# Slot weighing on GpSimd between the gathers, with host-packed weights and conv work moved forward

**Profile.** How to read it: one execution, slowest core, us unless ns; L and a number is a source line. 1 busy time by engine, 2 the same in 40 slices (tenths; PEclk the granted TensorE clock), 3 DMA queues, 4 the chain that set the end, 5 groups by cost and what they waited for, 6 DMA issues and landing times.

```text
span 532.4 us, 4006 instructions
## 1 busy us (share of the span) xinstructions
PE 236.4 (44%) x1067; PEld 136.4 (26%) x1067; DVE 386.4 (73%) x970; ACT 152.3 (29%) x302; POOL 286.7 (54%) x289
## 2 busy tenths in 40 slices
PE   0000029949996844790565660083065004991000
PEld 0000013427884513330112210062043003761000
DVE  5866997275568799899999999914930389207997
ACT  0382352414421112360999990000000000001100
POOL 9958823950001000177777777776777717770091
PEclk9999999978997565696678675555555555555555
DMA  8990001000000000000000000000321111000002
GB/s 248 203 164 2 0 1 59 1 1 0 1 1 1 1 0 0 33 11 10 10 10 12 11 10 9 11 11 9 109 12 10 10 50 22 10 10 4 0 0 79
DMA packets 28699, 15.24 MB, mean 29 GB/s; under 512 B 24020, under 2 KB 27172, under 8 KB 28164
## 3 DMA queue, kind: packets, MB, share of 16 engines
q1 hardware_dynamic: 20836, 12.03, 8.9%
q0 software_dynamic: 6608, 2.82, 5.3%
q10 hardware_dynamic: 1232, 0.13, 0.3%
HBM read 10.97 MB, written 4.00 MB: 28 GB/s over the span
## 4 chain that ended last, share of the span: by engine, by line
POOL 29%; DVE 13%; issue 10%; PE 8%; DMA 1%; POOLq 0%; ACT 0%; DVEq 0%
POOL stage_c L553 29%; PE bank L967 6%; DVE xin L1753 2%; DVE stage_b L1749 2%; DVE stage_a L1467 2%; PE bank L934 1%; PE bank L801 1%; DVE stage_c L1508 1%; DMA stage_c<-node_rows,senti 1%; DVE xn L1314 0%; DVE stage_a L1694 0%; DVE stage_a L1322 0%; DVE cand L1190 0%; DVE rows L1325 0%; POOLq L558 0%
## 5 line engine op out<-in xcount | busy, mean ns | idle before, releaser
L553 POOL DMA_INDIRECT stage_c<-node_rows,senti x160 | 154.6, 966 | 107.1 <-DVE senti L1375 57.1
L967 PE MATMUL bank<-stage_a 128*128 128x128 bf16 x256 | 65.2, 435 | 95.3 <-DVE stage_a L1467 95.3
L967 PEld LDWEIGHTS bank<-stage_a 128*128 128x128 bf16 x256 | 45.1, 178 | 115.2 <-DVE stage_a L1467 96.5
L743 ACT ACTIVATE stage_a<-stage_a,rows 128x176 f32<-128x176 bf16 x128 | 43.9, 462 | 15.7 <-DVE stage_a L1401 15.6
L1333 DVE MAX8 stage_c<-bank 128x8 f32<-128x192 f32 x128 | 37.7, 348 | 9.0 <-PE bank L902 8.6
L942 PE MATMUL bank<-xnT,w1s 64*128 64x512 f32 x64 | 25.3, 879 | 39.0 <-ACT hid L723 32.8
L569 POOL DMA_INDIRECT stage_c<-slot_rows,taili x32 | 30.2, 944 | 21.7 <-DMA slot_rows<-stage_c 12.2
L1432 DVE TENSOR_REDUCE dslot<-stage_a 128x176 f32<-128x5632 f32 x4 | 38.8, 9702 | 0.0
L1482 DVE TENSOR_TENSOR stage_c<-stage_c,dslot 128x448 f32<-128x448 f32 (+2 forms) x3 | 2.2, 736 | 47.9 <-DMA stage_c<-node_rows,senti 47.9
L902 PE MATMUL bank<-stage_c,owner_w 128*128 128x192 bf16 x128 | 24.4, 290 | 24.3 <-DVE stage_c L1333 24.1
L1467 DVE TENSOR_TENSOR stage_a<-bank,bdc 128x8192 bf16<-128x8192 bf16 x8 | 34.9, 4416 | 0.1
(11 more groups left out here) (336 smaller groups left out, 634.1 us busy)
## 6 DMA issues: line engine op xcount, KB each, us to landing
stage_a<-in_L_conv_protein_pair SPq DMA_DIRECT2D x8, 512.0 KB, 7.7
stage_c<-node_rows,senti POOLq DMA_INDIRECT x160, 2.3
stage_c<-in_L_ffn_edge_index SPq DMA_DIRECT2D x2, 1024.0 KB, 7.4
slot_rows<-stage_c SPq DMA_DIRECT2D x1, 1344.0 KB, 4.7
xin<-in_x SPq DMA_DIRECT2D x1, 1024.0 KB, 13.2
out<-xin SPq DMA_DIRECT2D x2, 352.0 KB, 2.7
stage_c<-slot_rows,taili POOLq DMA_INDIRECT x32, 2.3
slot_rows<-stage_c SPq DMA_DIRECT2D x1, 480.0 KB, 2.5
```

The source lines that it names most:

```text
L553: g.indirect_dma_start(out=gath[:, l, :], out_offset=None, in_=node_rows[:, :], in_offset=bass.IndirectOffsetOnAxis(ap=locali[:, 2, l:l + ...
L743: ins = a_.activation(segd[:, h % 2, j, :], seg[:, j, :], ACT.Copy, scale=rows[:, j, HF + HEADS + h:HF + HEADS + h + 1])
L967: mm = p_.matmul(pair_ps, high[:, :, c], low[:, :, c], start=(b == 0 and c == 0), stop=(b == OHB - 1 and c == PAIRS - 1))
```

**Old kernel.**

| | us |
|---|---|
| median of 3 runs | 538.45 (535.9 to 547.1) |
| the profiled execution's own time | 534.12 |
| its span, first to last instruction | 532.4 |
| busy: PE / DVE / ACT / POOL | 236.4 / 386.4 / 152.3 / 286.7 |
| chain of waits: POOL gathers, line 553 | 29% of the span |
| mean granted TensorE clock | 0.702 |

**Computes.**

```python
x = x + conv(_ln_c(x), protein_pair, compound_pair, z_mask, ...)   # x: 1 x 128 x 32 x 64, pair: 128 x 128 x 64
t = tokens(x)                                                      # 4096 tokens x 64
t = t + ffn(_ln_t(t), W_gat, att_src, att_dst, ..., edge_index)    # 262144 edges

def conv(z, ...):
    ab1 = sigmoid(lin(z_norm, g1)) * lin(z_norm, l1) * z_mask      # ab2, protein, compound alike
    block1 = einsum('bikc,bkjc->bijc', protein_processed, ab1)
    block2 = einsum('bikc,bjkc->bijc', ab2, compound_processed)
    return sigmoid(lin(z_norm, eg)) * lin(_ln(block1 + block2), las) * z_mask

def ffn(x, ...):
    h = (x_flat @ W_gat).reshape(M, HEADS, NUM_EXPERTS)            # M tokens, 4 heads, 4 experts
    src, dst = edges, and a loop for each of the M tokens
    e = leaky_relu(a_src[src] + a_dst[dst]); e_max = segment_max(e, dst)
    alpha = exp(e - e_max[dst]) / (segment_sum(...)[dst] + 1e-16)
    agg = segment_sum(h[src] * alpha[:, :, None], dst) + b_gat
    scores = layernorm(agg).reshape(M, HEADS, NUM_EXPERTS).mean(1)
    top 2 of 4 experts, softmax w, out += g * (gelu(x @ W1[ei] + b1[ei]) @ W2[ei] + b2[ei])
```

**Patch.** The slot weighing leaves ScalarE (128 activations, one per head and compound position) for GpSimd (32 products of four positions each), one after every third gather from slot 64 on. The heads' sums and the flag for more slots change place in the sweeps. The conv and expert weights come from the host transposed, block-diagonal and packed in three arrays (`early`, `biases`, `late`) in place of some 40 small loads with on-chip transposes and copies. The statistics are closed in three batches and x banks are read during the key reduction, ten protein banks ahead of the show loop, and the later conv steps, token scaling and token transposes at earlier show steps.

```diff
-WEIGH_FROM, WEIGH_EACH = 5, 12
-DSLOT_AT = (4, 7, 9, 20)
-MORE_AT = 6
+WEIGH_FROM, WEIGH_JS, WEIGH_EVERY = 64, 4, 3
+DSLOT_AT = (4, 6, 9, 20)
+MORE_AT = 8
...
-    EARLY = NX + NCP
-    BANK_FROM, BLOCK_EVERY = 2, 1
-    AT_TURN_AB, AT_BLOCKS, AT_SUM, AT_CENTER, AT_SUMSQ, AT_SCALE, AT_TURN_NB = 20, 21, 31, 33, 37, 41, 43
+    EARLY = NX + NCP + 10
+    BLOCK_EVERY = 1
+    AT_TURN_AB, AT_BLOCKS, AT_SUM, AT_CENTER, AT_SUMSQ, AT_SCALE, AT_TURN_NB = 8, 9, 20, 22, 26, 30, 32
-    AT_LAS = (45, 47, 49, 51)
-    AT_UPDATE = (47, 49, 51, 53)
-    AT_TOKENS, AT_TOKEN_SQUARES = 55, (58, 59)
-    ROWS_AFTER = 2
+    AT_LAS = (34, 36, 38, 40)
+    AT_UPDATE = (36, 38, 40, 42)
+    AT_TOKENS, AT_TOKEN_SQUARES, AT_TOKEN_SCALE, AT_TURN_XN = 44, (47, 48), 52, 54
+    batches = [(XT, CT + 2 * GT), (XT + CT + 2 * GT, 3 * GT), (XT + CT + 5 * GT, 3 * GT)]
+    ROWS_AFTER = 0
...
     def _(sp):
+        sp.dma_start(early_w[:, :], early[:, :]).then_inc(early_in, 16)
+        sp.dma_start(xin[:, :, :], x.rearrange("a i j e -> (a i) j e")).then_inc(x_in, 16)
         sp.dma_start(edst, edges[1].rearrange("(p c) -> p c", p=P)).then_inc(edges_in, 16)
         sp.dma_start(esrc, edges[0].rearrange("(p c) -> p c", p=P)).then_inc(edges_in, 16)
-        sp.dma_start(xin[:, :, :], x.rearrange("a i j e -> (a i) j e")).then_inc(x_in, 16)
+        sp.dma_start(bias_in[:, :], biases[:, :]).then_inc(bias_landed, 16)
...
-        for dst, src in loads[len(loads) // 2 + 3:]:
-            sp.dma_start(dst, src, allow_slow_non_contiguous=True).then_inc(params_in, 16)
+        sp.dma_start(late_w[:, :], late[:, :]).then_inc(late_in, 16)
...
-        for dst, src in late_loads:
-            g.dma_start(dst, src, allow_slow_non_contiguous=True).then_inc(late_in, 16)
...
+        def weigh(n):
+            h, j = n * WEIGH_JS // NC, n * WEIGH_JS % NC
+            js = slice(j, j + WEIGH_JS)
+            if j == 0:
+                pool.wait_ge(seg_ready, 1)
+                if h >= 2:
+                    pool.wait_ge(dslot_done, h - 1)
+            ins = g.tensor_tensor(segd[:, h % 2, js, :], seg[:, js, :], wide(rows[:, js, HF + HEADS + h], SLOTS), ALU.mult)
+            if j + WEIGH_JS == NC:
+                ins.then_inc(weighted, 1)
+
         for n, (a, b) in enumerate(zip(PARTS, PARTS[1:])):
             for l in range(a, min(b, SOMETIMES[0])):
...
                     .then_inc(gathered[n], 16)
+                if l >= WEIGH_FROM and (l - WEIGH_FROM) % WEIGH_EVERY == WEIGH_EVERY - 1:
+                    weigh((l - WEIGH_FROM) // WEIGH_EVERY)
...
-        def weigh(h, j):
-            if j == 0:
-                act.wait_ge(seg_ready, 1)
-                if h >= 2:
-                    act.wait_ge(dslot_done, h - 1)
-            ins = a_.activation(segd[:, h % 2, j, :], seg[:, j, :], ACT.Copy, scale=rows[:, j, HF + HEADS + h:HF + HEADS + h + 1])
...
+        def scale_batch(n):
+            a, m = batches[n]
+            dve.wait_ge(std_rest, n + 1)
+            v.reciprocal(trstd[:, a:a + m], tstd[:, a:a + m]).then_inc(rstd, 1)
+
         def statistics(n):
...
+            elif n == 3:
+                scale_batch(0)
+                for k in range(4):
+                    read_bank(k)
+                total(7)
+                total_sq(5)
+                total_sq(6)
+                for k in range(4, 8):
+                    read_bank(k)
...
-        token_scale()
         per_row = v3(coll, 8)
```

More of the change, by code:

```diff
@@ L81 @@
 GT = 16
+EARLY_COLS = 14 * E + 4 + NC
+LATE_COLS = 7 * HF + EXPERTS * (HIDDEN + E + 2)
 class Tally:
@@ L92, in up, with build @@
         return 1
-def build(nc, x, pp, comp, zmask, ln_w, ln_b, lnc_w, lnc_b, g1_w, g1_b, g2_w, g2_b, l1_w, l1_b, l2_w, l2_b,
-          eg_w, eg_b, las_w, las_b, W_gat, att_src, att_dst, b_gat, gamma, beta, W1_, b1, W2_, b2, edges, out,
-          force_general=False):
+def build(nc, x, pp, comp, edges, early, biases, late, out, force_general=False):
     ctx = ExitStack()
@@ L209, in build, with late_part @@
     before = sb("before", [P, EXPERTS, EXPERTS])
[L212 to L215, removed]
-    bias_in = sb("bias_in", [3, 4 * E])
[L217 to L223, removed]
-    bias1 = sb("bias1", [3, 4 * E])
-    wgat2 = sb("wgat2", [P, 2, HF])
-    att = sb("att", [P, 2, HF])
-    gat_aff = sb("gat_aff", [P, 3, HF])
-    beta_mean = sb("beta_mean", [P, EXPERTS])
[L229 to L233, removed]
+    early_w = sb("early_w", [P, EARLY_COLS])
+    raw_z = early_w[:, 0:6 * E]
+    raw_las = early_w[:, 10 * E:14 * E]
+    affine = early_w[:, 14 * E:14 * E + 4]
+    mask = early_w[:, 14 * E + 4:14 * E + 4 + NC]
+    bias_in = sb("bias_in", [3, 4 * E])
+    scaled_w = sb("scaled_w", [P, 10 * E])
+    bdz, bdp, bdcp = scaled_w[:, 0:6 * E], scaled_w[:, 6 * E:8 * E], scaled_w[:, 8 * E:10 * E]
+    bdlas = sb("bdlas", [P, 4 * E])
+    bias1 = sb("bias1", [3, 4 * E])
+    late_w = sb("late_w", [P, LATE_COLS])
+    late_at = [0]
+    def late_part(*shape):
+        n = 1
+        for d in shape:
+            n *= d
+        part = late_w[:, late_at[0]:late_at[0] + n]
+        late_at[0] += n
+        return part if len(shape) == 1 else part.rearrange("p (a b) -> p a b", a=shape[0])
+    wgat2, att, gat_aff = late_part(2, HF), late_part(2, HF), late_part(3, HF)
+    w1s, w2s, b1s, b2s = late_part(EXPERTS, HIDDEN), late_part(EXPERTS, E), late_part(EXPERTS), late_part(EXPERTS)
+    beta_mean = sb("beta_mean", [P, EXPERTS])
     xin = sb("xin", [P, NC, E])
@@ L497, in _ @@
         g.memset(per_dst[:, :], 0.0).then_inc(consts, 1)
-        for z in (bdz[:, :, :], bdp[:, :, :], bdcp[:, :, :], bdlas[:, :, :], bdc[:, :, :, :]):
-            g.memset(z, 0.0).then_inc(diagonals_zero, 1)
+        g.memset(bdc[:, :, :, :], 0.0).then_inc(diagonals_zero, 1)
         def clamped_keys():
@@ L523, in divide @@
             g.tensor_tensor(part, part, wide(trstd[:, a:a + m], E), ALU.mult).then_inc(normed, 1)
-        center(0)
-        center(1)
+        for n in range(3):
+            center(n)
         clamped_keys()
@@ L529, in _ @@
         divide(1)
-        for n in range(2, len(groups)):
+        for n in range(3, 7):
             center(n)
-        for n in range(2, len(groups)):
+        for n in range(2, 5):
+            divide(n)
+        center(7)
+        pool.wait_ge(row_weights, 1)
+        g.tensor_tensor(owner_w[:, :, :], row_w[:, :].unsqueeze(1).to_broadcast([P, RPT, P]), wide(row_block[:, :], P),
+                        ALU.mult).then_inc(owners_ready, 1)
+        center(8)
+        for n in range(5, 8):
+            divide(n)
+        center(9)
+        center(10)
+        for n in range(8, 11):
             divide(n)
         pool.wait_ge(bank_read, NX)
-        pool.wait_ge(params_in, 16 * len(loads))
-        g.tensor_tensor(ab2, ab[:, :, C:E].rearrange("p k c -> p c k"), mask[:, :].unsqueeze(1).to_broadcast([P, C, NC]),
+        pool.wait_ge(early_in, 16)
+        g.tensor_tensor(ab2, ab[:, :, C:E].rearrange("p k c -> p c k"), mask.unsqueeze(1).to_broadcast([P, C, NC]),
                         ALU.mult).then_inc(masked_ab, 1)
-        g.tensor_tensor(ab[:, :, 0:C], ab[:, :, 0:C], wide(mask[:, :], C), ALU.mult).then_inc(masked_ab, 1)
-        g.tensor_tensor(sig[:, :, E:2 * E], sig[:, :, E:2 * E], wide(mask[:, :], E), ALU.mult).then_inc(masked_ab, 1)
+        g.tensor_tensor(ab[:, :, 0:C], ab[:, :, 0:C], wide(mask, C), ALU.mult).then_inc(masked_ab, 1)
+        g.tensor_tensor(sig[:, :, E:2 * E], sig[:, :, E:2 * E], wide(mask, E), ALU.mult).then_inc(masked_ab, 1)
         pool.wait_ge(blocks_done, 2)
@@ L641, in sigmoid, with std_batch @@
                 a_.activation(psig[0:p_, n % 2], v3(ps[0:p_, :], E)[:, :, C:E], ACT.Sigmoid).then_inc(sigmoided, 1)
+        def std_batch(n):
+            act.wait_ge(sumsq, 5 + 3 * n)
+            a, m = batches[n]
+            a_.activation(tstd[:, a:a + m], tssq[:, a:a + m], ACT.Sqrt, bias=eps[:, 1:2], scale=1.0 / E).then_inc(std_rest, 1)
         act.wait_ge(consts, 1)
+        square(0)
+        square(1)
         act.wait_ge(edges_in, 32)
@@ L663, in _ @@
         a_.activation(yscratch, clamped, ACT.Sign, accum_out=counts[:, 3:4]).then_inc(keys_counted, 1)
[L664 to L668, removed]
+        square(3)
         copy_tile(0)
         copy_tile(1)
-        for n in range(NX):
-            if n in (4, 8):
-                copy_tile(n // 4 + 1)
+        square(4)
+        square(5)
+        std_batch(0)
+        for n in range(4):
+            sigmoid(n)
+        copy_tile(2)
+        square(6)
+        for n in range(4, 8):
+            sigmoid(n)
+        copy_tile(3)
+        square(7)
+        square(8)
+        std_batch(1)
+        for n in range(8, 12):
             sigmoid(n)
         copy_tile(4)
+        square(9)
+        square(10)
+        for n in range(12, NX):
+            sigmoid(n)
+        std_batch(2)
         copy_tile(5)
@@ L708, in _ @@
                     copy_turned(n + 2 + b, tT[:, b])
[L710 to L715, removed]
```

(177 more changed lines are left out.)

78 lines of the change are left out of this document (18 added, 60 removed).

**Predicted.** The prediction took GpSimd's gather stream to set the time from 223.5 us. From 538 us, 53 for a longer stream plus 50 for later VectorE work minus 27 for earlier gathers gave 614 us, range 594 to 637.

**After the run.** New time over old: 1.1595, so slower.

| | before | after |
|---|---|---|
| median of 10 runs, us | 541.56 (533.69 to 551.5) | 622.3 (620.53 to 627.01) |
| ratio | | 1.1595, 95% interval 1.1532 to 1.1657 |
| span of the profiled execution, us | 532.4 | 619.6 |
| busy DVE / POOL / ACT, us | 386.4 / 286.7 / 152.3 | 396.1 / 313.6 / 115.5 |
| mean granted TensorE clock | 0.702 | 0.642 |

A forecast was written before the change was run, and what follows sets the result against it.

The forecast's parts named there:

- the main cause: Gather stream on GpSimd from 223.5 us: it sets the time, so weighing pieces put into it lengthen the kernel.
- The second term: VectorE behind the last piece: sum, three batches and scans take 70 us where 20 us stood before, adding 50 us.
- The first term: GpSimd's gather stream: 32 weighing pieces at 1.65 us each, gaps included, add 53 us before the last piece ends.
- The third term: Part before the gathers: hidden sigmoid waits, packed weights and moved token steps start them 27 us earlier, 10 to 40.
- The other side: Whole kernel: pieces wholly beside gathers, early part giving back 50 us, fourth sum still late: about 535 us; 2% faster, 2% same.

**Why the prediction was right, and where its terms were off.**

The forecast was 614 us (594 to 637), slower by over 2%. Measured were 622.3 us. The direction and the main cause held; of its three terms one was right, one mis-sized, and one failed.

**The main cause.** Weighing on GpSimd costs 86 us of 622.3: with the weighing alone put back on ScalarE the kernel took 535.9 us, 0.997 of before. It costs twice. GpSimd's stream of gathers is on the path that sets the end, and 32 pieces of 1.38 us lengthen it; and the fourth head's sum, with all that stands behind it on VectorE, comes only after the last piece.

**The second term, VectorE's order, said 50 us: right.** The step was that one sum, two comparison batches and the first scan, done beside the gathers before, would line up behind the last piece. From the end of the stream to the end of the third batch the traces show 70.0 us against 18.6, so 51.4 more. It was shown from both sides. With the same pieces placed after gathers 33 to 64, so that the added work stayed and only the sums came early, the kernel took 576.8 us, 45.5 less. With no piece on GpSimd, but the last weighing on ScalarE held until the last gather, it took 591.1 us in its one execution, 55 more than without that wait. VectorE's total work from the first gather on didn't change (224.5 and 224.8 us); only its place did.

**The first term, the longer stream, said 53 us: mis-sized, 36.8 us.** The mechanism held, but the piece was put too dear. I took 1.65 us for one: 1.35 us from a range of 1.3 to 1.87 (the row of 1822 ns for 1024 elements gives 1.25 when scaled to 704), and a gap of 0.3 us. The piece took 1.38 us, with no gap in front, and the gap behind it fell from 0.30 to 0.16 us. Three gathers and a piece take 5.04 us where three gathers took 3.75: 1.29 us each, 41 in all. Against that the stream before had 4.9 us over 160 even gathers (204.6 us; 159 steps of 1.25 us and the last one's 0.94 make 199.7), and after only 0.4: before, 3 us of it were slow gathers beside VectorE's scans, which now come behind the stream, and 1.6 us one pause of 1.89 us behind the 113th gather, 0.49 us in after. That makes 36.8. By the Trainium skill (GPSIMD Engine Reference, 3.1 Elementwise, side-by-side cycle accounting) a `tensor_tensor` add of 2048 fp32 elements takes 4497 ns on GpSimd, which scaled to 704 elements gives an estimate of 1.55 us. Two fp32 products of 128x2048 in this trace agree with the page's figure (4.50 and 4.55 us); the piece's 1.38 us is 11% less than the estimate, and here one input is bf16 and the other a broadcast.

**The third term, the earlier start, said 27 us, 10 to 40: it failed.** The first gather started at 222.6 us instead of 223.5, below even the range's lower end. The step that failed is the one from waits to time: that VectorE's 10.6 us of waiting for the sigmoids of the conv banks, hidden behind the statistics batches, and the other waits of the early part would bring the gathers forward by as much. That wait did fall, to 2.6 us. But others grew, as the waits of DVE in after show (total us, times, longest):

```profile
DVE stats L1029 <- ACT hid L617: 6.5, 1, 6.5
...
DVE stats L1119 <- ACT stats L646: 4.6, 2, 4.0
DVE stage_b L1091 <- ACT stage_b L633: 2.6, 3, 1.2
```

VectorE waits 11.1 us here for ScalarE's squares and deviations, where it waited 4.2 us for squares before, since each statistics batch is a round trip between the two that stands in VectorE's order; a wait of 6.7 us for ScalarE's count of the keys is gone. The sum of all this up to the first gather, in windows as above, is for before and after:

```profile
0.00:223.52 223.52, 114.30 (x621) 72.60 (x623) 162.38 (x497) 67.86 (x101) 85.74 (x90) 0.87 0.20 43
0.00:222.60 222.60, 128.18 (x626) 79.29 (x628) 170.92 (x488) 74.01 (x110) 70.52 (x71) 0.81 0.19 44
```

VectorE's idle time fell from 61.1 to 51.7 us, by 9.5 us and not 27. Its busy time rose from 162.4 to 170.9 us and took 8.5 of them back, and four small instructions that took many times their length beside a GpSimd product are 8.6 us of it (last section). So the 0.9 us that was left is accounted for: less idle time gave 9.5, more busy time took 8.5. Why those four are slow is read from the trace and not isolated by a run.

Order played a part too. The waits above, and the reads of 16 x banks and 4 compound banks, now stand ahead of the chain that turns the edge keys into features for the show loop (the 64 steps that send each partition its keys): the features left at 107 us instead of 88, the loop began at 132 instead of 118, and though it was 12 us shorter (75 against 87) it ended at 207 instead of 205. Moving the key chain ahead of them, with the weighing on ScalarE, gave 5.4 us (530.5 against 535.9). The ten protein banks now read before the loop took about 18 us there (107 to 125 us), as they wait for their sigmoids (15.6 us in all, 15.2 before) wherever they stand.

Of the sum, 53 + 50 - 27 = 76, the traces gave 37 + 51 - 1 = 87. The total came within 8 us because the first term was 16 us too high and the third 26 us too generous, with opposite effect; that is luck. The start of the sum, 538 us, was the median of three runs; ten gave 541.6, the profiled execution 534.1.

**The other side**, free pieces and 50 us given back early, had neither half: the pieces ran wholly in line with the gathers, and the early part gave 1 us. By its own terms it also comes to 538 us (538 + 50 - 50), not 535.

**What to carry to other kernels.**

An engine that issues a stream of indirect gathers is busy with them: arithmetic in between lengthens the stream almost one for one (1.29 us for a product of 1.38), however idle its share of busy time (51 to 54% here) looks. Before work is moved to another engine or slowed, ask what stands behind its last result in the consumer's program order: 51 of 87 us came from there, and placing the same 32 pieces earlier won half of the loss back. A wait that a reordering hides is gained only if the next thing in the same order is ready, and if the work itself doesn't get slower where it now stands: compare an engine's idle and its busy time up to the point that counts.

**What the runs showed that I had not expected.**

Small VectorE instructions took many times their length while GpSimd ran a product. Timeline of after, POOL:

```profile
31.28 4.50 POOL L479 TENSOR_TENSOR stage_c<-stage_c,stage_b 128x2048 f32<-128x2048 f32 x1
35.86 4.55 POOL L481 TENSOR_TENSOR stage_c<-stage_c,stage_b 128x2048 f32<-128x2048 f32 x1
...
94.19 2.86 POOL L523 TENSOR_TENSOR stage_b<-stage_b,early_w 128x1024 f32<-128x1024 f32 x1
96.99 1.95 POOL L525 TENSOR_TENSOR stage_b<-stage_b,early_w 128x1024 f32<-128x1024 f32 x1
```

and DVE:

```profile
34.33 1.50 DVE L1107 SCALAR_TENSOR_TENSOR xr<-stats,xr 128x32 f32<-128x32 f32 x1
35.87 0.19 DVE L1109 TENSOR_TENSOR xr<-xr 128x32 f32<-128x32 f32 x1
...
36.83 3.64 DVE L1113 TENSOR_TENSOR stats<-xr 128x32 f32<-128x32 f32 x1
...
94.73 2.45 DVE L1209 COPY dslot<-cand 128x224 f32<-128x224 f32 x1
97.10 1.95 DVE L1210 COPY sent<-cand 128x160 f32<-128x160 f32 x1
```

Each of the four slow ones ends within 0.15 us of the end of GpSimd's product: 34.33 + 1.50 = 35.83 and 35.78; 36.83 + 3.64 = 40.47 and 40.41; 97.18 and 97.05; 99.05 and 98.94. The same four took 0.28, 0.19, 0.26 and 0.22 us in the kernel before, so this is 8.6 us of VectorE's time ahead of the show loop. In the kernel with the key chain moved ahead the two copies ran at 66.6 us, between two GpSimd products, and took 0.27 and 0.24 us again. This reading rests on the coincident ends; no run isolates it. The Trainium skill (SBUF — State Buffer, Who interferes with whom) says that VectorE and GpSimd share a pair of SBUF ports, taken by a copy in a two-port mode and, against a GpSimd instruction that reads SBUF, by one with two SBUF inputs, and that whoever comes second is fully blocked; the four instructions here agree with that, though the trace doesn't show in which mode the two copies ran. One product of the same form, at 35.87 us, took its usual 0.19 us although GpSimd's product had started at 35.86; which of the two had the ports first the trace can't tell. Two reductions from 40.39 us on, beside GpSimd's next product, took their usual length (2.33 us together).

Gathers, too, were slowed beside VectorE. Timelines of POOL and of DVE in the kernel before:

```profile
373.19 2.48 POOL L553 DMA_INDIRECT stage_c<-node_rows,senti  x1 [0.30 <-issue]
375.98 1.21 POOL L553 DMA_INDIRECT stage_c<-node_rows,senti  x1 [0.30 <-issue]
```

```profile
372.84 2.02 DVE L1502 TENSOR_TENSOR stage_c<-stage_c 128x1792 f32<-128x1792 f32 x1
374.89 6.83 DVE L1508 TENSOR_TENSOR_SCAN stage_c<-stage_c 128x112 f32<-128x112 f32 x20
```

A gather usually took 0.94 us. The slow one stands beside the first scan in each of the four kernels that run this scan beside gathers (2.47 or 2.48 us). With the last weighing held until the last gather the scans came behind the stream, no gather took over 1.17 us, and the stream was 3.1 us shorter.
